# Six query evacuations move to ScalarE, job semaphores are split by bank, and the jobs of a batch are placed anew

### What is the reference?

```python
# _layernorm: (x - mean) / sqrt(var + 1e-5)
x = x + attn(_layernorm(x), Wq, Wk, Wv, Wo)
x = x + ffn(_layernorm(x), ln1_g, ln1_b, w1, b1, ln2_g, ln2_b, w2, b2)

def attn(X, Wq, Wk, Wv, Wo):       # 16 query heads, 4 key heads, head size 64
    Q, K, V = X @ Wq, X @ Wk, X @ Wv
    logits = einsum('bhts', Q / 8, K)
    M = causal & (j < 4 | j >= i - 63)      # 4 sink keys and a window of 64
    P = softmax over the keys that M lets through
    return (P @ V) @ Wo

def ffn(x, ...):                   # hidden size 1024
    h = layer_norm(x, ln1_g, ln1_b) @ ternary(w1).T + b1
    h = layer_norm(gelu(h), ln2_g, ln2_b)
    return h @ ternary(w2).T + b2
```

### What does the change do?

Six of the eight query jobs (all but Q 3 and Q 7) are taken out of PSUM by ScalarE with a scaled copy (`query_part`), not by VectorE. Since two engines now free banks, `job_free` becomes three semaphores, one for each bank. In several rounds the early and the late job change places, X 0 moves from round 3 to round 4, and X is normalised two tiles in round 2 and two in round 3. Value moves of tiles 1 and 2 both wait for job K 1 in round 1. VectorE forms the low part of the outputs ahead of the reciprocals, and ScalarE the high part between the exponentials of the two units. The other waits on `job_free` are rewritten in the same manner.

```diff
@@ -248,19 +248,19 @@
 
 
 
-        JOBS_AT = {0: [("Q", 4, 0), ("O", 4, -1), ("V", 2, 0), ("T", 0, 4), ("T", 1, 4), ("T", 2, 4)],
-                   1: [("Q", 5, 0), ("K", 1, 0), ("V", 3, 0), ("T", 3, 4), ("T", 4, 4), ("T", 5, 4)],
-                   2: [("Q", 6, 0), ("O", 5, -1), ("T", 6, 4), ("T", 7, 4)],
-                   3: [("Q", 7, 0), ("O", 6, -1), ("X", 0, 1), ("B", 0, 4)],
-                   4: [("X", 1, 1), ("O", 7, -1), ("O", 0, 0), ("B", 1, 4)],
-                   5: [("Q", 0, 1), ("O", 1, 0), ("B", 2, 4)],
-                   6: [("Q", 1, 1), ("K", 0, 1)],
-                   7: [("S", 0, 3), ("Q", 2, 1), ("O", 2, 0), ("V", 0, 1), ("S", 1, 3)],
+        JOBS_AT = {0: [("O", 4, -1), ("Q", 4, 0), ("V", 2, 0), ("T", 0, 4), ("T", 1, 4), ("T", 2, 4)],
+                   1: [("K", 1, 0), ("Q", 5, 0), ("V", 3, 0), ("T", 3, 4), ("T", 4, 4), ("T", 5, 4)],
+                   2: [("O", 5, -1), ("Q", 6, 0), ("T", 6, 4), ("T", 7, 4)],
+                   3: [("Q", 7, 0), ("O", 6, -1), ("B", 0, 4)],
+                   4: [("X", 0, 1), ("X", 1, 1), ("O", 7, -1), ("O", 0, 0), ("B", 1, 4)],
+                   5: [("O", 1, 0), ("Q", 0, 1), ("B", 2, 4)],
+                   6: [("K", 0, 1), ("Q", 1, 1)],
+                   7: [("S", 0, 3), ("O", 2, 0), ("Q", 2, 1), ("V", 0, 1), ("S", 1, 3)],
                    8: [("Q", 3, 1), ("O", 3, 0), ("V", 1, 1)]}
 
         SUM_ROUNDS, TERN_ROUND = (5, 6), 8
         MOMENT_ROUND, SCALE_ROUND = 6, 8
-        LN_ROUNDS, XN_ROUND = {0: (0, 1), 1: (2, 3)}, 2
+        LN_ROUNDS, XN_ROUNDS = {0: (0, 1), 1: (2, 3)}, {2: (0, 1), 3: (2, 3)}
 
 
         KEY_ROUNDS = {0: (slice(4, 8), 0, 0), 2: (slice(0, 1), 1, 0), 3: (slice(1, 4), 1, 0), 5: (slice(4, 8), 1, 0),
@@ -287,13 +287,15 @@
         MOVES = [len(pieces(t)) + len(SINKS_WITH[t]) for t in range(NQ)]
 
 
-        MOVE_AT = {0: (1, 0, ("Q", 4, 0)), 1: (2, 0, ("Q", 5, 0)), 2: (3, 0, ("V", 3, 0)), 8: (0, 1, ("V", 1, 1))}
+        MOVE_AT = {1: ((1, 0, ("K", 1, 0)), (2, 0, ("K", 1, 0))), 2: ((3, 0, ("V", 3, 0)),), 8: ((0, 1, ("Q", 3, 1)),)}
 
 
         LAST_WRITER = (1, 4, 6, 8)
 
         ORDER = [j for d in range(ROUNDS) for j in JOBS_AT[d]]
         HI_ORDER = [j for j in ORDER if j[0] == "X"]
+
+        ACT_JOBS = [j for j in ORDER if j[0] == "Q" and j[1] not in (3, 7)]
         JOBS, HIS = sum(j[2] < 2 for j in ORDER), len(HI_ORDER)
         PREV_JOBS, NEXT_JOBS, LAST_JOBS, DRAIN_JOBS = (sum(j[2] == r for j in ORDER) for r in (-1, 1, 3, 4))
         NEXT_HIS = sum(j[2] == 1 for j in HI_ORDER)
@@ -331,12 +333,23 @@
             n = [j for j in HI_ORDER if has(phase, j[2])].index(job)
             return n + (HIS if phase == PRE else NEXT_HIS)
 
+        def bank_free(b, offset):
+
+            return job_free[offset % JOB_BANKS], at(b, JOBS // JOB_BANKS, offset // JOB_BANKS + 1)
+
+        def taken_out(b, offset):
+            return job_free[offset % JOB_BANKS], at(b, JOBS // JOB_BANKS, offset // JOB_BANKS + 2)
+
+        def all_taken_out(eng):
+            for i in range(JOB_BANKS):
+                eng.wait_ge(job_free[i], 1 + (ALL_JOBS - i + JOB_BANKS - 1) // JOB_BANKS)
+
         def job_done(phase, b, kind, i):
             job = [j for j in ORDER if j[:2] == (kind, i)][0]
             if job[2] == 1:
                 before = {FIRST: PRE, MID: MID, LAST: MID}[phase]
-                return at(b, JOBS, job_offset(before, job) - JOBS + JOB_BANKS + 1)
-            return at(b, JOBS, job_offset(phase, job) + JOB_BANKS + 1)
+                return taken_out(b, job_offset(before, job) - JOBS)
+            return taken_out(b, job_offset(phase, job))
 
         ALL_JOBS = B * JOBS + LAST_JOBS + DRAIN_JOBS
         ALL_UNITS = B * STEPS
@@ -423,11 +436,11 @@
                         sp.wait_ge(x_loaded, 16 + 16 * c)
                         sp.dma_start(x_all[:, NQ * c:NQ * c + NQ, :], x_tiles[:, NQ * c:NQ * c + NQ, :])\
                           .then_inc(x_loaded, 16)
-                    if d in MOVE_AT and has(phase, MOVE_AT[d][1]):
-                        t, _, behind = MOVE_AT[d]
-                        move_values(phase, b, t, behind)
+                    for t, when, behind in MOVE_AT.get(d, ()):
+                        if has(phase, when):
+                            move_values(phase, b, t, behind)
                     if phase == LAST and d == 4:
-                        sp.wait_ge(job_free, job_done(phase, b, "Q", 7))
+                        sp.wait_ge(*job_done(phase, b, "Q", 7))
                         sp.dma_start(w_raw1[:, :].rearrange("p (n d) -> p n d", n=KF),
                                      w1.rearrange("(n p) d -> p n d", p=P)).then_inc(w_loaded[0], 16)
                         sp.wait_ge(score_mm, at(b, 2 * STEPS, 2 * PAIR))
@@ -571,6 +584,14 @@
                 ins = act.activation(xt_hi[:, i, :], ps[:, :], ACT.Copy)
                 ins.then_inc(job_hi, 1)
 
+            def query_part(phase, b, job):
+                _, i, _ = job
+                offset = job_offset(phase, job)
+                ps = ps_job[offset % JOB_BANKS]
+                act.wait_ge(job_mm, at(b, JOBS, offset + 1))
+                act.activation(qq[i // REP][:, :, i % REP, :], ps[:, :].rearrange("p (h e) -> p h e", e=2), ACT.Copy,
+                               scale=SCALE).then_inc(job_free[offset % JOB_BANKS], 1)
+
             def exps(b, u):
                 un = Unit(u)
                 if u % 2 == 0:
@@ -612,14 +633,19 @@
                     for of, batch, job in late_jobs_before(phase, b, d):
                         if job in HI_ORDER:
                             hi_part(of, batch, job)
+                        elif job in ACT_JOBS:
+                            query_part(of, batch, job)
                     if has(phase, 0):
                         exps(b, 2 * d)
-                        exps(b, 2 * d + 1)
                     for job in early_jobs(phase, d):
                         if job in HI_ORDER:
                             hi_part(phase, b, job)
+                        elif job in ACT_JOBS:
+                            query_part(phase, b, job)
                     if has(phase, 0 if d >= 2 else -1):
                         y_hi_part(b, d - 2)
+                    if has(phase, 0):
+                        exps(b, 2 * d + 1)
                     if has(phase, 0 if d >= 1 else -1):
                         pt_part(b, d - 1)
                     if phase == PRE and d == 4:
...
@@ -750,10 +776,10 @@
                 else:
                     row = x_all[:, bass.ds(at(b, NQ, i % NQ + NQ * job[2]), 1), :].rearrange("p o d -> p (o d)")
                     ins = dve.tensor_tensor(row, row, ps[:, 0:D], ALU.add)
-                ins.then_inc(job_free, 1)
+                ins.then_inc(job_free[offset % JOB_BANKS], 1)
 
             def result_stats(phase, b, job):
-                dve.wait_ge(job_free, at(b, JOBS, job_offset(phase, job) + JOB_BANKS + 1))
+                dve.wait_ge(*taken_out(b, job_offset(phase, job)))
                 tile = bass.ds(at(b, NQ, job[1] - NQ + NQ * job[2]), 1)
                 dve.bn_stats(x_stats[:, tile, :].rearrange("p o s -> p (o s)"),
                              x_all[:, tile, :].rearrange("p o d -> p (o d)"))
@@ -857,16 +883,18 @@
             def body(phase, b):
                 for d in range(ROUNDS):
                     for of, batch, job in late_jobs_before(phase, b, d):
-                        lo_part(of, batch, job)
+                        if job not in ACT_JOBS:
+                            lo_part(of, batch, job)
                     if has(phase, 0):
                         mask_and_max(b, 2 * d)
                         mask_and_max(b, 2 * d + 1)
                     for job in early_jobs(phase, d):
-                        lo_part(phase, b, job)
+                        if job not in ACT_JOBS:
+                            lo_part(phase, b, job)
+                    if has(phase, 0 if d >= 2 else -1):
+                        y_lo_part(b, d - 2)
                     if has(phase, 0):
                         reciprocals(b, d)
-                    if has(phase, 0 if d >= 2 else -1):
-                        y_lo_part(b, d - 2)
                     for job in jobs_of(phase, d - 1) if d else []:
                         if job[0] == "O" and job[1] >= NQ:
                             result_stats(phase, b, job)
@@ -875,10 +903,10 @@
                             token_stats(b, tile)
                     if phase == PRE and d == 1:
                         build_masks()
-                    if has(phase, 1) and d == XN_ROUND:
-                        for tile in range(NQ):
+                    if has(phase, 1) and d in XN_ROUNDS:
+                        for tile in XN_ROUNDS[d]:
                             normalise(b, tile)
-                    if phase == PRE and d == XN_ROUND:
+                    if phase == PRE and d == 3:
                         weight_lo_part(0)
                     if phase == PRE and d == 4:
```

(28 more changed lines are left out.)

### What did one profiled run look like?

How to read it: one execution, slowest core, us unless ns; L and a number is a source line. 1 busy time by engine, 2 the same in 40 slices (tenths; PEclk the granted TensorE clock), 3 DMA queues, 4 the chain that set the end, 5 groups by cost and what they waited for, 6 DMA issues and landing times.

```text
span 684.2 us, 16783 instructions
## 1 busy us (share of the span) xinstructions
PE 624.4 (91%) x4860; PEld 526.2 (77%) x4860; DVE 494.3 (72%) x2304; ACT 472.0 (69%) x1553; POOL 298.5 (44%) x340
## 2 busy tenths in 40 slices
PE   1887998998999999899999989997697999999996
PEld 1666887887888778778878878885575999999995
DVE  5676677768667777776866777576775888888884
ACT  3167766766766775766676767685506999999994
POOL 1143433324244244233334234242504777777774
PEclk9999999999999999999999999997999999999999
DMA  7125010001001001000100100032000000000000
GB/s 192 34 68 163 7 38 18 1 21 31 0 4 42 6 0 35 17 0 14 37 0 1 36 14 0 23 92 102 1 1 31 24 31 23 31 23 31 24 33 31
DMA packets 23600, 21.86 MB, mean 32 GB/s; under 512 B 4928, under 2 KB 22800, under 8 KB 23568
## 3 DMA queue, kind: packets, MB, share of 16 engines
q1 hardware_dynamic: 21664, 18.85, 9.0%
q10 hardware_dynamic: 1904, 2.62, 1.4%
HBM read 10.23 MB, written 4.19 MB: 21 GB/s over the span
## 4 chain that ended last, share of the span: by engine, by line
PE 60%; ACT 17%; DVE 12%; issue 9%; DVEq 1%; DMA 1%; ACTq 0%
ACT probs L583 12%; PE ps_job L972 7%; PE ps_job L974 6%; PE ps_job L973 6%; PE ps_y L1019 6%; PE ps_score L989 5%; PE ps_pt L1000 5%; PE ps_o L1103 4%; PE ps_o L1104 4%; PE ps_z L1103 4%; PE ps_z L1104 4%; PE ps_th L1116 4%; DVE xn L814 2%; ACT y_hi L605 2%; DVE stats L798 2%
## 5 line engine op out<-in xcount | busy, mean ns | idle before, releaser
L583 ACT ACTIVATE probs<-probs,neg_max 120x128 f32<-120x128 f32 (+3 forms) x544 | 206.7, 381 | 162.5 <-DVE neg_max L774 162.5
L505 POOL TENSOR_TENSOR probs<-probs,row_rec 120x512 f32<-120x512 f32 (+1 forms) x144 | 133.7, 949 | 295.4 <-DVE row_rec L785 295.4
L583 ACT ACTIVATION_READ_ACCUMULATOR probs<-probs,neg_max 120x1 f32 (+2 forms) x544 | 101.8, 187 | 0.0
L774 DVE CUSTOM_DVE_ANT_0 probs<-ps_score,mask_block 120x128 f32<-120x128 f32 (+1 forms) x416 | 92.7, 281 | 7.7 <-issue 7.1
L1019 PE MATMUL ps_y<-pt,v_all 128*64 128x240 f32 (+3 forms) x576 | 73.3, 376 | 23.0 <-ACT pt L595 20.2
L529 POOL TENSOR_TENSOR hg<-hid,gain 128x1024 f32<-128x1024 f32 x32 | 77.1, 2409 | 36.8 <-ACT hid L640 36.8
L989 PE MATMUL ps_score<-kb,q 64*120 64x128 f32 (+3 forms) x1088 | 78.8, 283 | 3.3 <-DVE neg_max L774 3.0
L972 PE MATMUL ps_job<-wo_hi,y_hi 128*128 128x256 f32 x256 | 77.2, 301 | 0.0
L989 PEld LDWEIGHTS ps_score<-kb,q 64*120 64x120 f32 (+2 forms) x1088 | 65.2, 182 | 15.3 <-issue 4.2
L1000 PE MATMUL ps_pt<-ident,probs 120*128 120x120 f32 (+3 forms) x544 | 70.2, 272 | 2.6 <-POOL probs L505 2.6
L724 DVE TENSOR_SCALAR q<-ps_job 128x512 f32<-128x512 f32 x64 | 44.4, 693 | 38.6 <-PE ps_job L974 38.6
(11 more groups left out here) (137 smaller groups left out, 1481.2 us busy)
## 6 DMA issues: line engine op xcount, KB each, us to landing
x_all<-in_L_attn_X_dram SPq DMA_DIRECT2D x8, 512.0 KB, 3.5
out_dram<-f_out SPq DMA_DIRECT2D x32, 128.0 KB, 1.7
w_raw<-in_L_ffn_w_dram SPq DMA_DIRECT2D x2, 1024.0 KB, 7.3
v_all<-v_st SPq DMA_DIRECT2D x16, 112.0 KB
st_wq<-in_L_attn_Wq_dram ACTq DMA_DIRECT2D x1, 1024.0 KB, 8.2
st_wo<-in_L_attn_Wo_dram ACTq DMA_DIRECT2D x4, 256.0 KB, 10.6
v_all<-v_st SPq DMA_DIRECT2D x16, 64.0 KB
v_all<-v_all SPq DMA_DIRECT2D x56, 4.0 KB
```

The costliest lines, as they stand in the source:

```text
L505: pool.tensor_tensor(p, p, row_rec[0:un.rows, un.slot, 0:2 * un.groups].unsqueeze(2) .to_broadcast([un.rows, 2 * un.groups, un.keys]), ALU ...
L583: last = act.activation(p, p, ACT.Exp, scale=-1.0, bias=neg_max[0:un.rows, un.slot, 2 * r + g:2 * r + g + 1], accum_out=row_sum[0:un.rows, ...
L774: last = dve.tensor_tensor_reduce(probs[0:un.rows, u // 2 % 3, un.slot, group, 0:un.keys], ps_score[g][0:un.rows, col:col + un.keys], mask ...
```

### How long did it take before?

| | |
|---|---|
| time, median of 3 runs | 683.19 us |
| profiled execution, its own time | 685.99 us |
| its span in the trace | 684.2 us |
| TensorE matmul busy | 624.4 us (91%) |
| TensorE weight load busy | 526.2 us (77%) |
| VectorE busy | 494.3 us (72%) |
| ScalarE busy | 472.0 us (69%) |
| GpSimd busy | 298.5 us (44%) |
| mean granted TensorE clock | 0.985 |

### What happened to the run time?

The edit saved 1.3% of the run time.

The changed kernel takes 675.32 us (674.89 to 676.09, four runs) against 683.31 us before: 8.0 us less, a ratio of 0.9867 with a 95% interval of 0.9844 to 0.989. Its profiled execution took 675.26 us, with a span of 673.4 us.

A forecast was written before the change was run, and what follows sets the result against it. The prediction took TensorE to bound the attention batches. Shorter waits were to win 12 us and the clock 2 us, with 2 us taken off for the value moves: 12 us less, 671 us, range 663 to 680 us.

The forecast's parts named there:

- The wait and its cause: Round 4's outputs product waits 1.53 us for ScalarE's copy of the transposed probabilities, ending a loop between VectorE and ScalarE.
- The main term: Attention batches: next masks and the copy come about 2 us earlier, winning 1.3 to 1.9 us per batch, 12 us over all.
- a term of the other sign: Copies of the values start about 6 us later and land about when round 4 asks for them: 2 us taken off.
- the waits of TensorE are all there is to win: Attention batches, 80 to 440 us: the change can win 11.3 us in twelve waits, what they drag behind, and little else.
- The six query evacuations: On ScalarE: each costs about half of the copy's 0.95 us, in time in which ScalarE waits for masks.
- each part of the change shortens the loop: Masks-to-masks loop: low part (0.69 us) leaves, two normalisations (1.3 us) move on, addition moves early; ScalarE pays back about 0.5 us.
- the two normalisations moved a round on: VectorE, behind the reciprocals: moving two of four normalisations one round later takes 1.3 us off the loop.
- the clock: After the long wait the granted clock fell to 0.94 for 27 us, costing 1.6 us; 2 us counted as won in all.
- the value moves: Value transfers in the queue, 5.43 us for the first eight, start about 6 us later; 2 us taken off the gain.
- The strongest way to the other side: Value moves of two tiles land 2 us late for rounds 4 and 5 in every batch: 688 us; slower had chance 0.07.

### Why was the prediction right, and where its sizes were off?

Forecast were 671 us, 663 to 680, and faster with a chance of 0.87. Measured were 675.32 us, 8.0 us less instead of 12. The wait and its cause were right. The main term was too large, and a term of the other sign that did not come made up for part of it, which was luck.

**The main cause, shown.** TensorE bounds the attention batches, and of the 1.88 us that it waited in a batch it lost 1.53 us at one place, the outputs product of round 4, which waited for ScalarE's copy of the transposed probabilities. The wait was the end of a loop through VectorE, whose masks of round 3 stood behind four normalisations of x. The change starts these masks and the copy 2.06 us earlier, and the wait falls to 0.20 us. That the loop through VectorE was the cause, and not the load of the engines, is shown by the kernel before with its four normalisations moved ahead of the reciprocals and nothing else: 670.93 us against 685.49 on the same chip, with the 1.53 us wait gone. A batch fell from 57.21 to 55.6 us there.

**Right: the waits of TensorE are all there is to win.** TensorE's own work in a batch was 55.34 us before and 55.42 after, and with every wait gone (the changed kernel with its normalisations ahead of the reciprocals) a batch took 55.44 us. The shift of 20.5 us off VectorE and 26.4 us onto ScalarE counted only by what it did to these waits. The six query evacuations cost ScalarE 0.63 us each in the median, in time in which it waited for masks. The prediction put them at half of 0.95 us; the miss cost nothing, since in round 3 ScalarE still waited 0.89 us for masks behind one.

**Right in kind: each part of the change shortens the loop.** With the queries back on VectorE alone the kernel took 685.4 us; with the low part behind the reciprocals again 687.9 us; with all four normalisations in round 2 again 690.9 us. To the kernel before, on the same chips, that is 0.9999, 1.0051 and 1.0074, where the whole change has 0.9867. These losses do not add up, since each brings back waits on the same product and, in part, the drops of the clock; with the first two undone together, and ScalarE's old order, it took 691.3 us, 1.0088 of the kernel before. The prediction gave the departure of the query evacuations from VectorE no worth. In the kernel before they stood behind the masks, ahead of a wait of 1.30 us; the changed order puts them directly ahead of the masks, and there each would hold the loop up by 0.69 us. One path the prediction had not seen: the low part also frees the PSUM bank of the outputs product, and with it behind the reciprocals that product waited 1.1 us for it.

**Off in size: the two normalisations moved a round on.** The prediction took 1.3 us off the loop for them, half of the 2.61 us of four, and did not ask what they do in round 3. They measured 1.44 us in round 2 and 1.96 us in round 3, since both pairs now stand right behind the reciprocals, where GpSimd multiplies the probabilities. In round 3 the X product of round 4 waits for them, 0.69 us a batch. So a batch won 57.21 - 56.37 = 0.84 us where 1.3 to 1.9 were counted, although the copy came the 2 us earlier that were forecast. With the two pairs ahead of the reciprocals each normalisation took 0.41 us, the X wait vanished, a batch fell to 55.44 us and the whole to 669.6 us. This one term is more than the whole miss of 4 us: 0.9 us over seven batches is 6.3 us.

**Off: the clock.** The prediction counted 2 us for the granted clock. In the trace of the kernel before it fell in two of six middle batches, 1.65 us each, 3.3 us in all, and in that of the changed kernel in none. But that execution of the kernel before took 2.7 us more than the median, so that of these 3.3 us the medians hold, as an estimate, about 0.6.

**Off, and it made up for part of the rest: the value moves.** The prediction took 2 us off for the copies of the values, which now start 6.1 us later in a batch. The start came as forecast, the cost did not: in the changed kernel TensorE never waits for them. The last transfer of the second group was issued by 277.62 us, and the outputs product of round 4 began 0.24 us after the end of the probabilities' copy, as it did before the change (285.94 to 286.18). The strongest way to the other side, 688 us through these moves in every batch, did not happen. The margin is thin in the first batch, though: with the normalisations ahead of the reciprocals the product of round 4 waited 1.17 us for the moves there, and with the queries back on VectorE 2.11 us. An undoing of the moves alone was not tried.

Added up for the medians, as an estimate from the traces: the batches gave 7.5 us where 12 were counted (six times 0.84, 1.1 in the first and 1.4 in the last), the clock 0.6 where 2 were, and the moves took nothing where 2 were.

### What carries over to other kernels?

When the bounding engine waits at one point of a round, follow the wait back to the in-order engine that feeds it, and look at what stands between its last needed result and its next one: moving that work into a wait which the same engine already has (here 1.30 us ahead of the reciprocals) was worth 14.6 us, more than the whole change (8.0 us) with its 48 evacuations on another engine. Part of the worth is that the work itself shrank there, from 2.61 to 1.38 us, and that the clock fell less. Price a moved instruction by its neighbours at the new place: one and the same line may take 0.4 or 1.1 us. After removing a wait, look for the next consumer of the moved work; here 0.69 us a batch came back as a wait of the X product.

### What did the runs show of the hardware?

- A VectorE normalisation (tensor_scalar, 128x256, SBUF to SBUF) takes 0.40 us with GpSimd at rest and up to 1.13 us while GpSimd multiplies the probabilities. In round 2 of the changed kernel the first started at 272.84 us, ahead of GpSimd, and took 0.40; the second started at 273.1, just behind GpSimd's multiplication of 1.13 us that began at 273.0, and ended 0.15 us after it. The two of round 3 took 0.92 and 1.13 us in the same way, each ending 0.15 us after a multiplication. GpSimd's own multiplication, begun while the first normalisation of round 2 was under way, took 1.13 us, where that of round 3, begun ahead of any, took 1.04. The longer time shows as duration, not as a wait. The Trainium skill's page "SBUF — State Buffer", section "Who interferes with whom", says that a VectorE tensor_scalar, in a mode that uses two pairs of SBUF ports, and a GpSimd instruction share one pair as an exclusive lock: whichever issues first has it for the whole instruction, and the other is fully blocked. These rows agree with it: the normalisations behind a multiplication ended 0.15 us after it and the one ahead of it took 0.40 us.
- The granted clock fell behind short waits, and not each time: after 1.53 us in two of six batches of the kernel before, after 1.89 us in four of six with the normalisations in one round, and there the outputs product took 1.75 us instead of 1.03. With waits of 0.8 and 0.7 us in round 4, and 0.66 us in round 3, it fell in one of six; with 1.07 and 0.47 us in none. In the 3.4 us behind the 1.53 us wait it was granted at 0.53, with TensorE busy. It costs about 1.6 us each time, as much as the wait itself. Which of the batches it hits was not settled.
